# A Mamba and mixture-of-experts layer on one core: the stretch between the last scan and the first expert rearranged

**Trace summary.** The page is one execution under the profiler, slowest core; times in us unless marked ns, Lnnn a source line. Parts: engine busy times, 40 slices in busy tenths (PEclk is TensorE's granted clock), DMA queues, the critical chain, the costliest instruction groups (busy, mean ns, idle before and its releaser), DMA issues. The chain is left out here.

```text
span 422.2 us, 4594 instructions
## 1 busy us (share of the span) xinstructions
PE 282.2 (67%) x1366; PEld 193.5 (46%) x1380; DVE 289.0 (68%) x439; ACT 187.9 (45%) x360; POOL 267.1 (63%) x239
## 2 busy tenths in 40 slices
PE   7757777747687865684444994664179999999300
PEld 4535444424564433573332451223165888887300
DVE  0959999969999979989999999964000121112136
ACT  4494754585644665644543434511204332223005
POOL 3504889765878859997879775877610255546740
PEclk9988998969988796875585899998568999999955
DMA  7050356461122152122113220001051233221173
GB/s 216 0 202 2 115 214 190 139 203 54 51 106 99 51 157 65 62 86 90 51 50 118 70 95 19 0 6 47 32 145 56 91 111 111 80 81 55 39 205 99
DMA packets 30264, 38.68 MB, mean 92 GB/s; under 512 B 3590, under 2 KB 21707, under 8 KB 30240
## 3 DMA queue, kind: packets, MB, share of 16 engines
q1 hardware_dynamic: 26960, 33.32, 25.0%
q0 software_dynamic: 2304, 4.24, 3.0%
q10 hardware_dynamic: 976, 0.83, 0.6%
HBM read 28.01 MB, written 10.69 MB: 92 GB/s over the span
## 5 line engine op out<-in xcount | busy, mean ns | idle before, releaser
L1115 POOL TENSOR_TENSOR product<-state,c_wide 128x1024 f32<-128x1024 f32 x64 | 149.6, 2340 | 64.7 <-DVE state L1314 37.6
L842 ACT ACTIVATE psum<-dt,a_neg 128x512 f32<-128x512 f32 x128 | 88.0, 689 | 112.7 <-DVE state L1314 112.6
L560 PE MATMUL psum<-ident,product 128*128 128x128 f32 x384 | 60.0, 308 | 41.8 <-POOL product L1115 41.4
L1314 DVE TENSOR_TENSOR_SCAN state<-psum,carry,drive 128x512 f32<-128x512 f32 x64 | 79.8, 1274 | 4.4 <-ACT psum L842 4.2
L1298 DVE TENSOR_TENSOR drive<-dtu,psum 128x1024 f32<-128x1024 f32 x64 | 76.9, 1201 | 4.4 <-PE psum L544 2.4
L560 PEld LDWEIGHTS psum<-ident,product 128*128 128x128 f32 x384 | 50.5, 160 | 61.7 <-POOL product L1115 56.4
L1314 DVE TENSOR_TENSOR_SCAN state<-psum,drive 128x512 f32<-128x512 f32 x64 | 75.4, 1212 | 2.4 <-ACT psum L842 2.2
L1236 POOL DMA_INDIRECT result_rows<-state,result_at x40 | 38.9, 971 | 53.5 <-DVE state L1515 43.1
L712 PE MATMUL psum<-product,fc_sb 128*128 128x320 f32 x128 | 39.2, 463 | 2.1 <-DVE product L1496 1.1
L555 PE MATMUL psum<-product,ident 128*128 128x512 f32 x64 | 32.1, 630 | 10.8 <-POOL product L1115 10.7
L1190 POOL DMA_INDIRECT slot_rows<-sent,scatter_at x32 | 32.8, 1024 | 8.0 <-issue 6.4
(11 more groups left out here) (202 smaller groups left out, 403.6 us busy)
## 6 DMA issues: line engine op xcount, KB each, us to landing
c_wide<-c_rows SPq DMA_DIRECT2D x32, 512.0 KB, 3.9
slot_rows<-blank SPq DMA_DIRECT2D x8, 325.0 KB, 4.5
c_wide<-slot_rows SPq DMA_DIRECT2D x8, 325.0 KB, 4.4
result_rows<-zeros SPq DMA_DIRECT2D x8, 256.0 KB, 5.0
fc_sb<-in_c_fc SPq DMA_DIRECT2D x8, 256.0 KB, 3.2
proj_sb<-in_c_proj SPq DMA_DIRECT2D x8, 256.0 KB, 3.0
c_wide<-result_rows SPq DMA_DIRECT2D x8, 256.0 KB, 5.1
x_tok<-in_x SPq DMA_DIRECT2D x4, 256.0 KB, 6.3
```

Source lines behind the costliest of these rows:

```text
L560: last = nc.tensor.matmul(y_part(j, d), product[:, i, d, j * P:(j + 1) * P], ident[:, :], is_transpose=True, start=False, stop=True, skip_ ...
L842: nc.scalar.activation(psum[:, A_BANK + d, :], dt[:, q % 2, d, :], ACT.Exp, scale=a_neg[:, n:n + 1]).then_inc(decay_ready, 1)
L1115: nc.gpsimd.tensor_tensor(product[:, U % PRODUCTS, channels, :], state[:, U % RING, channels, :], wide, ALU.mult).then_inc(product_ready, 1)
L1314: nc.vector.tensor_tensor_scan(state[:, U % RING, d, :], psum[:, A_BANK + d, :], drive[:, U % 2, d, :], before, ALU.mult, ALU.add).then_in ...
```

**Starting point.**

| | before |
|---|---|
| median of 3 runs, us | 427.25 (426.7 to 429.26) |
| the profiled execution, us | 424.14 |
| its span, us | 422.2 |
| TensorE busy | 282.2 us (67%) |
| VectorE busy | 289.0 us (68%) |
| ScalarE busy | 187.9 us (45%) |
| GpSimd busy | 267.1 us (63%) |
| clock granted to TensorE, mean | 0.843 |

**Computes.**

```python
# Mamba: D_INNER 256, D_STATE 16, D_CONV 4
x_in, z = split(x @ W_in);  x_conv = silu(causal_conv(x_in) + conv_b)
B, C = split(x_conv @ W_x); dt = softplus(x_conv @ W_dt + b_dt)
h = exp(dt * A) * h + (dt * x_conv) * B        # scan over 1024 tokens, for each of 16 states
y = (sum over n of h * C + x_conv * D) * silu(z)
x = layernorm(x + y @ W_out)
# experts: 8, top 2 of each token, capacity 640, hidden 512
logits = x @ w_g; top 2, softmax over them (others at -1e9); rank of each choice by cumsum,
choices beyond the capacity dropped
x = layernorm(x + sum over kept choices of weight * (gelu(x @ c_fc[e]) @ c_proj[e]))
```

**Patch.** The loops of TensorE, VectorE, GpSimd and ScalarE are changed as follows. The two halves of the last product are summed each on its own, d = 1 (made by VectorE) first; gate and projection go by halves of the channels where they went by halves of the tokens, and the x part of the projection stands ahead of the last two sums. GpSimd issues no scatter between its last two products. Score, sum and weights of the last quarter are made by VectorE (`score_last`, `share_last`) instead of GpSimd. A copy of the running marks moves from VectorE to ScalarE (`carry_marks`). In the loop the weights and the scatters stand one to two steps earlier. The 30 transposes become 26 matmuls.

```diff
@@ -281,7 +281,7 @@
         chosen_ready = sem("chosen_ready")
-        ranks_counted = sem("ranks_counted")
+        marks_carried = sem("marks_carried")
         ranks_taken = sem("ranks_taken")
@@ -339,9 +339,9 @@
         EXPS = [0, 11, 11, 10]
-        ADD = [0, 12, 12, 11]
-        SHARE = [0, 13, 13, 12]
-        PLACE = [0, 15, 15, 14]
+        ADD = [0, 11, 11, 10]
+        SHARE = [0, 12, 12, 11]
+        PLACE = [0, 13, 13, 12]
@@ -550,8 +550,6 @@
                     for d in range(DT):
-                        if U == LAST and d == DT - 1:
-                            pe.wait_ge(last_product_ready, 1)
                         nc.tensor.matmul(psum[:, Y_BANK + d, :], ident[:, :], product[:, i, d, :],
@@ -561,6 +559,17 @@
+            def add_last():
+                i = LAST % PRODUCTS
+                for d in (1, 0):
+                    if d:
+                        pe.wait_ge(last_product_ready, 1)
+                    else:
+                        pe.wait_ge(product_ready, LAST + 1)
+                    nc.tensor.matmul(psum[:, Y_BANK + d, :], ident[:, :], product[:, i, d, :],
+                                     start=False, stop=True, skip_group_check=True).then_inc(summed, 1)
@@ -598,22 +607,37 @@
             def project_out(q, pair):
-                if q == NQ - 1:
-                    pe.wait_ge(gated, 2 * q + pair + 1)
-                    rows = z_last
-                else:
-                    for d in "ab":
-                        turned, before = JOB[f"y{q}{d}"]
-                        pe.wait_ge(w_taken[turned], before + 1)
-                    rows = y_chan
+                for d in "ab":
+                    turned, before = JOB[f"y{q}{d}"]
+                    pe.wait_ge(w_taken[turned], before + 1)
                 bank, made = job_bank(f"out{q}{'ab'[pair]}")
...
                     for k in range(DT):
-                        nc.tensor.matmul(out_tile(q, j), rows[:, k, j * P:(j + 1) * P], w_cat[:, k, :], start=(k == 0), stop=False)
+                        nc.tensor.matmul(out_tile(q, j), y_chan[:, k, j * P:(j + 1) * P], w_cat[:, k, :], start=(k == 0), stop=False)
                     t = PAD + c * CH + j * P
...
+            def project_last_x():
+                q = NQ - 1
+                b, c = divmod(q, NCH)
+                job_bank(f"out{q}a")
+                job_bank(f"out{q}b")
+                for j in range(TPC):
+                    t = PAD + c * CH + j * P
+                    nc.tensor.matmul(out_tile(q, j), x_chan[:, b, t:t + P], center[:, :], start=(j % 2 == 0), stop=False, skip_group_check=True)
...
+            def project_last():
+                q = NQ - 1
+                for k in (1, 0):
+                    pe.wait_ge(gated, 2 * q + (1 if k else 2))
+                    for j in range(TPC):
+                        last = nc.tensor.matmul(out_tile(q, j), z_last[:, k, j * P:(j + 1) * P], w_cat[:, k, :], start=False, stop=(k == 0),
+                                                skip_group_check=True)
+                        if k == 0 and j % 2:
+                            last.then_inc(w_made[JOB[f"out{q}{'ab'[j // 2]}"][0]], 1)
@@ -684,10 +708,10 @@
                         conv_job(3, 1, range(2 * (n - 12), 2 * (n - 11)))
+            project_last_x()
             add_to_y(LAST - 1)
-            add_to_y(LAST)
-            for pair in range(2):
-                project_out(NQ - 1, pair)
+            add_last()
+            project_last()
             count_choices(NQ - 1)
@@ -738,9 +762,11 @@
+            pe.wait_ge(seconds_sent, 16 * (TILES - TPC))
             pe.wait_ge(firsts_sent, 16 * TILES)
-            for _ in range(30):
-                nc.tensor.transpose(psum[:, 2, 0:P], ident[:, :], ident[:, :])
+            for _ in range(26):
+                nc.tensor.matmul(psum[:, 2, 0:P], ident[:, :], ident[:, :], start=True, stop=True)
             turn_rows(0, 0)
@@ -954,6 +980,11 @@
+            def carry_marks(q):
+                act.wait_ge(ranks_taken, q)
+                nc.scalar.activation(marks[:, 0:TOP_K, :, 0], marks_sum[:, :, :, TPC], ACT.Copy).then_inc(marks_carried, 1)
@@ -990,6 +1021,10 @@
                         copy_y(q - 1)
+                    if q >= 2 and n == 1:
+                        carry_marks(q - 1)
+                    if q == NQ - 1 and n == EXPS[q] + 2:
+                        carry_marks(q)
                     if n == SORT[q]:
@@ -1195,6 +1230,8 @@
+            EARLY = D_STATE - PLACE[1]
+            U_PLACE = (NQ - 1) * D_STATE + PLACE[NQ - 1]
             for U in range(LAST + 1):
@@ -1215,14 +1252,11 @@
                         gp.wait_ge(sent_tagged, 1)
-                    if n >= PLACE[q]:
+                    if n >= PLACE[q] and U < LAST - 1:
                         scatter_some(q - 1, n - PLACE[q], 1)
-                    if q >= 2 and n < RUNS // NQ - 1:
-                        scatter_some(q - 2, n + 1, 1)
-            scatter_some(NQ - 2, 2, RUNS // NQ - 2)
-            score(NQ - 1)
-            add_exps(NQ - 1)
-            weigh(NQ - 1)
+                    if q >= 2 and n < RUNS // NQ - EARLY:
+                        scatter_some(q - 2, n + EARLY, 1)
+            scatter_some(NQ - 2, LAST - 1 - U_PLACE, RUNS // NQ - (LAST - 1 - U_PLACE))
             scatter_some(NQ - 1, 0, RUNS // NQ)
@@ -1320,12 +1354,10 @@
-            def gate_last(half):
-                tokens = slice(half * CH // 2, (half + 1) * CH // 2)
+            def gate_last(d):
                 dve.wait_ge(z_ready, DT * NQ)
-                dve.wait_ge(summed, DT * (LAST + 1))
-                part = z_last[:, :, tokens]
-                nc.vector.tensor_tensor(part, part, psum[:, Y_BANK:Y_BANK + DT, tokens], ALU.mult).then_inc(gated, 1)
+                dve.wait_ge(summed, DT * LAST + (1 if d else 2))
+                nc.vector.tensor_tensor(z_last[:, d, :], z_last[:, d, :], psum[:, Y_BANK + d, :], ALU.mult).then_inc(gated, 1)
@@ -1360,8 +1392,7 @@
                 if q:
-                    dve.wait_ge(ranks_taken, q)
-                    chain(nc.vector.tensor_copy(marks[:, 0:TOP_K, :, 0], marks_sum[:, :, :, TPC]))
+                    dve.wait_ge(marks_carried, q)
                 chain(nc.vector.tensor_tensor(marks[:, 0:TOP_K, :, 1:], experts.unsqueeze(2).to_broadcast([P, TOP_K, N_EXP, TPC]),
@@ -1403,6 +1434,32 @@
+            def score_last():
+                q = NQ - 1
+                tiles = slice(TPC * q, TPC * (q + 1))
+                dve.wait_ge(rstd1_guessed, q + 1)
+                nc.vector.tensor_scalar(half_var[:, tiles], sum_squares[:, tiles], EPS, -0.5, ALU.add, ALU.mult).then_inc(dve_step, 1)
+                step.up()
+                chain(nc.vector.tensor_tensor(newton1[:, :], rstd1[:, tiles], rstd1[:, tiles], ALU.mult))
+                chain(nc.vector.tensor_tensor(newton1[:, :], newton1[:, :], half_var[:, tiles], ALU.mult))
+                nc.vector.scalar_tensor_tensor(rstd1[:, tiles], newton1[:, :], 1.5, rstd1[:, tiles], ALU.add, ALU.mult).then_inc(rstd1_ready, 1)
+                dve.wait_ge(rstd1_ready, q + 1)
+                chain(nc.vector.tensor_tensor(top[:, :, :], sorted_logits[:, tiles, 0:TOP_K].rearrange("p j k -> p k j"),
+                                              rstd1[:, tiles].unsqueeze(1).to_broadcast([P, TOP_K, TPC]), ALU.mult))
+                chain(nc.vector.tensor_scalar(peak[:, :], top[:, 0, :], NEG_INF, None, ALU.max))
+                nc.vector.tensor_scalar(above[:, TOP_K, :], peak[:, :], -1.0, NEG_INF, ALU.mult, ALU.add).then_inc(above_ready, 1)
+                nc.vector.tensor_tensor(above[:, 0:TOP_K, :], top[:, :, :], peak[:, :].unsqueeze(1).to_broadcast([P, TOP_K, TPC]),
+                                        ALU.subtract).then_inc(above_ready, 1)
...
+            def share_last():
+                dve.wait_ge(exps_ready, NQ)
+                chain(nc.vector.tensor_tensor(denom[:, :], exps[:, 0, :], exps[:, 1, :], ALU.add))
+                chain(nc.vector.scalar_tensor_tensor(denom[:, :], exps[:, TOP_K, :], float(N_EXP - TOP_K), denom[:, :], ALU.mult, ALU.add))
+                chain(nc.vector.reciprocal(denom[:, :], denom[:, :]))
+                nc.vector.tensor_tensor(weight[:, :, :], exps[:, 0:TOP_K, :], denom[:, :].unsqueeze(1).to_broadcast([P, TOP_K, TPC]),
+                                        ALU.mult).then_inc(weight_ready, 1)
@@ -1454,13 +1511,14 @@
                                     ALU.mult).then_inc(last_product_ready, 1)
-            for half in range(2):
-                gate_last(half)
+            gate_last(1)
+            gate_last(0)
             sort(NQ - 1)
             mark(NQ - 1)
+            score_last()
             take_ranks(NQ - 1)
             place(NQ - 1)
-            share(NQ - 1)
+            share_last()
             place_weights(NQ - 1)
```

**Predicted.** VectorE's scans were taken to pace the main loop, one chain to run from last scan to first expert. Terms: -4.3 (weights earlier) + 0.8 (warm-up) - 3.2 (first layer) = -6.7 us, giving 420.5 us, range 417.6 to 424.3.

**Outcome.** Change in run time: -2.5%.

The changed kernel takes 416.14 us (median of 4, 414.87 to 416.81) against 426.98 us for the one before, measured with it (426.55 to 429.26): 10.8 us less, ratio 0.9745, 95% interval 0.9706 to 0.9784. The profiled execution took 416.17 us with a span of 414.4. The forecast was 420.5 us, range 417.6 to 424.3: right in direction, 4.4 us short.

What follows compares the result with a forecast made beforehand.

Steps and rivals of the forecast that it cites:

- The loop, taken as hardly touched: Main loop, paced by VectorE's scans: the change hardly touches it; no gain was counted there.
- The chain behind the last scan: From last scan to the last quarter's weights: with routing steps on VectorE, weights written near 292.9, 4.3 us earlier.
- the scatter taken out from between the last two products: Behind the last scan: GpSimd's last half product waits for a 1.53 us scatter, which goes away.
- sums, gate and projection: Behind the last products: summing and gating half by half, x part projected earlier, should win another 1.3 us.
- The six older scatters off the path: GpSimd's queue before the last quarter's scatters: six older ones through at about 290.5, landed by 292.8, before the weights.
- The warm-up: Before the first expert: 26 matmuls take about 8.9 us, giving back 0.8; first layer at full clock wins 3.2.

**Why the prediction missed: the loop was taken as untouched.**

The kernel went from 426.98 to 416.14 us, by 10.8; the forecast was 6.7 less, 420.5 us, with 417.6 as its low end. The profiled spans, 424.4 and 414.4 us, differ by 10.0: 3.6 in the scan loop, 4.1 between last scan and the weights of the last quarter, 2.6 by TensorE's clock, with 0.3 lost in small differences elsewhere. The last two had been forecast, at 4.3 and 2.4 us. The loop had not, and its 3.6 us are most of what was missing; in three later traces that keep the part of the change in question it is 4.3 to 4.4. The rest, 0.8 us between spans and medians, is within the spread of the runs.

**The loop, taken as hardly touched (missed, the main cause of the miss).** Each quarter's routing had a copy on VectorE of 16 bfloat16 marks from SBUF to SBUF, now on ScalarE. The prediction held that the change hardly touches the scans, and gave this move no term, though it names VectorE as what paces the loop. In the last quarter the copy takes 0.19 us. But in the third and fourth quarters of the loop it starts just after a GpSimd product and takes 2.34 and 2.33 us, until that product ends, and VectorE's scans, which pace the loop, wait behind it. The steps that hold it fell from 6.87 and 6.97 to 4.49 and 4.61 us, 4.7 us in all. With the copy alone put back on VectorE the kernel took 420.31 us (0.9875 of the kernel before measured with it, where the changed kernel has 0.9745), with both steps at 6.85 and 6.98. With the same marks moved by VectorE as a product that has one operand in PSUM it took 416.77 us (0.9769), the operation at 0.20 us. These two ran on one chip, 3.5 us apart. That run changed the operation together with its operand, but two copies out of PSUM took 0.23 us beside a GpSimd operation of 2.35, and four searches for maxima from SBUF to SBUF 0.37, so what is held is neither every copy nor all work within SBUF, but the copy from SBUF to SBUF. The row that would have told was in the trace of before: a copy of 16 elements in 2.34 us, next to others of 0.24.

The Trainium skill, SBUF — State Buffer, section Who interferes with whom, has this rule: VectorE and GpSimd share a pair of SBUF ports, copies from SBUF to SBUF in VectorE's two-port modes take it, and the one that comes second waits until the other's instruction is through. By that rule, the traces agree: the held copy ends 0.05 us after the product, and the form with a PSUM operand passes.

**What the loop gave back (not forecast).** Sum and share of the softmax stand a step earlier in the loop, and the step that now holds the share grew in each quarter: 3.48 to 3.83, 3.36 to 4.06 and 3.48 to 3.80 us, 1.4 in all. At the second of them VectorE stands 0.41 us for GpSimd's sum, which comes only behind a product:

```profile
203.78 2.36 POOL L1150 TENSOR_TENSOR product<-state,c_wide 128x1024 f32<-128x1024 f32 x1
...
206.66 0.20 POOL L1205 TENSOR_TENSOR denom<-denom,others 128x4 f32<-128x4 f32 x1
...
206.89 0.18 DVE L1436 RECIPROCAL denom<-denom 128x4 f32<-128x4 f32 x1 [0.41 <-POOL denom L1205]
```

No run undid this part alone, so it is read from the traces, not shown by an experiment. The marks' 4.7 less these 1.4 leave 3.3 of the 3.6 us; the rest is in steps that vary from execution to execution.

**The chain behind the last scan, forecast at 4.3 us less (right in size, by other terms).** The weights come 4.1 us sooner behind the last scan: 16.08 to 11.93 us. The forecast counted 1.5 us for the scatter taken out from between the last two products. In the changed kernel it is worth 0.1: put back alone, it left the end of the sums at 4.24 us behind the last scan against 4.13. In both, TensorE is still busy with the sum of the state before when VectorE's half is there, and that sum sets the time. VectorE's half did become slower: without the scatter it meets GpSimd's work and takes 2.00 us, not 0.69, but it was not what TensorE waited for. VectorE starts it at 278.22 while GpSimd's last whole product still runs, and the half product follows without a gap. The same section of the Trainium skill says that a VectorE instruction with two SBUF inputs contends with a GpSimd one that reads SBUF; the trace agrees, with 2.00 against 0.69 us.

What did pay is read from where GpSimd begins the routing. In the kernel before the path from the last scan to the weights runs through GpSimd's queue: its half product and eight older scatters (the last seven at one every 1.28 us) stand ahead of the routing, which begins 11.96 us behind the last scan. ScalarE's last squares, which its first step needs, had been there for 2.1 us (290.95 to 293.06):

```profile
290.75 0.20 ACT L933 ACTIVATION_READ_ACCUMULATOR squares<-psum 128x1 f32 x1
...
292.02 0.97 POOL L1190 DMA_INDIRECT slot_rows<-sent,scatter_at  x1 [0.30 <-issue]
```

In the second trace of that kernel the last copy of the logits came 5.17 us behind the sums instead of 3.93, and the weights stood where they had (16.08 and 16.04). With the routing put back on GpSimd in the changed kernel six scatters stand there and not eight, as the others are issued earlier in the loop; the routing began 9.40 us behind the last scan and the weights came at 13.48. So by the traces some 2.6 us of the 4.1 are two scatters fewer ahead of the routing, and 1.5 the routing on VectorE, which takes the queue off the path. Only then does the path run through sums, gate and projection. These became shorter (last scan to end of the sums 5.08 to 4.13 us, from there to the last copy of the logits 3.93 to 2.15), 2.7 us together where the forecast had 1.3 beside the scatter's 1.5, and with their old lengths the 11.93 us would be some 14.7, an estimate from these four numbers. No run put them back, so what they carry is not shown.

**The six older scatters off the path (right).** In the changed kernel GpSimd stands idle 3.58 us between the last of them and the first of the last quarter's.

**The warm-up, forecast at 3.2 us won and 0.8 lost (right in kind and nearly in size).** The experts' stretch, from the first layer to the last second layer, fell by 2.8 us, the way from the weights to the first layer grew by 0.2; the 26 matmuls took 8.64 us where 8.9 were forecast. With the 30 transposes put back alone the first layer took 6.74 us against 4.55 and the kernel 417.65 us. The transposes raised the clock as well, but TensorE then stood 2.33 us, and the clock was at 0.50 when the first layer began. What the matmuls did was to reach up to the arrival of the rows. Whether longer transposes would do the same was not tried. The Trainium skill, TensorE: Matmul & The Clock Gate, section PE-mode transpose, says that the full clock does not engage in transpose mode; here the granted clock was 1.00 by the end of 30 float32 transposes, and the measurement decides.

**The base of the sum (a trap that cost nothing).** The first trace of before belongs to an execution of 424.14 us, 2.8 below its median. Profiled again, the unchanged kernel took 426.28, with two stops of 2.5 us idle on VectorE in the last result tiles that the first trace lacks; the changed kernel has them too. Against the first trace alone the change would seem to give 2.3 us back in the tail.

**What to carry to other kernels.**

Before a small VectorE operation is called cheap, look up each of its times, not its mean: one of 16 elements that takes as long as GpSimd's product beside it is being held, and it holds all that stands behind it. Here it could go to ScalarE or take a PSUM operand. When work is taken out of an engine's queue, ask what the next step waits for: in this kernel a scatter was nearly free where TensorE's sum ended last (0.1 us), and by the traces each one stood for 1.28 us of the path where GpSimd's queue was the path. And let warm-up work of TensorE last until the data is there.

**What the runs showed of the hardware.**

A copy of 16 bfloat16 values between SBUF tiles took 0.19 us alone and 2.34 us beside a GpSimd product of 2.35; the same values times a PSUM tile took 0.20 us beside the same product. Two copies out of PSUM (128x16 each) took 0.23 us together beside a GpSimd operation of 2.35, and four MAX8 within SBUF 0.37. GpSimd's indirect scatters followed each other at 1.28 us, 0.97 busy and 0.30 between. VectorE's product of two SBUF tiles (128x512) took 0.69 us beside GpSimd's indirect scatter, and 2.00 beside GpSimd's products, where it had started before the second of them. The granted clock rose under transposes about as late as under matmuls: between 300 and 302 after a start at 296.06, and between 302 and 304 after a start at 297.30.
